# Three single-pass products of halves for the q, k and v projections, with the low half made by VectorE

## The diff under test

Wq, Wk and Wv are split once, ahead of the rows, into a high half rounded to fp32r and a low half (the rest), by VectorE. The transposed input is split in each step: ScalarE writes the high half from PSUM, and VectorE subtracts it from the same PSUM bank to make the low half. Its place in VectorE's list is between the mask add and the maximum. Each fp32 product becomes three products of fp32r operands, high by high, low weight by high input, high weight by low input. The function `soft` is cut in two, `masked` and `maxima`. The raw weights land in buffers that the rows use later, and some routing tiles move to memory that the rows use otherwise.

```diff
-                xnT = sbr("xnT", [P, KC, ST])
-                wq_sb, wk_sb, wv_sb = (sbr(n, [P, KC, C]) for n in ("wq_sb", "wk_sb", "wv_sb"))
+                xT_high, xT_low = (sbr(n, [P, KC, ST], F32R) for n in ("xT_high", "xT_low"))
+                wq_hl, wk_hl, wv_hl = ([sbr(f"{n}_{part}", [P, KC, C], F32R) for part in ("high", "low")]
+                                       for n in ("wq", "wk", "wv"))
...
                     need(pe, xnT_done, q.index)
+                    need(pe, xT_low_done, q.index)
                     four_transposes(ps_p[0], xn[:, q.par]).then_inc(xT_ready, 1)
...
                     need(pe, xnT_done, q.index + 1)
-                    for bank, wt, taken, ready in ((1, wq_sb, q_done, q_ready), (2, wk_sb, k_done, k_ready)):
+                    terms = [(0, xT_high, c) for c in range(KC)] + [(1, xT_high, c) for c in range(KC)] + [
+                        (0, xT_low, c) for c in range(KC)]
+                    for bank, wt, taken, ready in ((1, wq_hl, q_done, q_ready), (2, wk_hl, k_done, k_ready)):
                         need(pe, taken, q.index)
-                        for m in range(KC):
-                            for c in range(KC):
+                        for k, (part, x_, c) in enumerate(terms):
+                            if bank == 1 and k == 2 * KC:
+                                need(pe, xT_low_done, q.index + 1)
+                                settle(pe)
+                            for m in range(KC):
                                 last = nc.tensor.matmul(ps_p[bank][:, ST * m:ST * m + ST],
-                                                        wt[:, c, P * m:P * m + P], xnT[:, c, :],
-                                                        start=(c == 0), stop=(c == KC - 1))
+                                                        wt[part][:, c, P * m:P * m + P], x_[:, c, :],
+                                                        start=(k + m == 0), stop=(k == 3 * KC - 1 and m == 1))
                         last.then_inc(ready, 1)
                     need(pe, v_done, q.index)
-                    for t in range(TT):
-                        for c in range(KC):
-                            last = nc.tensor.matmul(ps_p[3][:, C * t:C * t + C], xnT[:, c, P * t:P * t + P],
-                                                    wv_sb[:, c, :], start=(c == 0), stop=(c == KC - 1))
+                    for k, (part, x_, c) in enumerate(terms):
+                        for t in range(TT):
+                            last = nc.tensor.matmul(ps_p[3][:, C * t:C * t + C], x_[:, c, P * t:P * t + P],
+                                                    wv_hl[part][:, c, :], start=(k + t == 0),
+                                                    stop=(k == 3 * KC - 1 and t == 1))
                     last.then_inc(v_ready, 1)
...
-                    nc.scalar.activation(xnT[:, :, :].rearrange("p c t -> p (c t)"), ps_p[0][:, :], ACT.Copy
+                    nc.scalar.activation(xT_high[:, :, :].rearrange("p c t -> p (c t)"), ps_p[0][:, :], ACT.Copy
                                          ).then_inc(xnT_done, 1)
...
+            for (high, low), raw in ((wq_hl, xn[:, 0]), (wk_hl, xn[:, 1]), (wv_hl, xb_st[:, 0])):
+                nc.vector.tensor_copy(high[:, :, :], raw).then_inc(rows_split, 1)
+            dve.wait_ge(rows_split, 3)
+            for (high, low), raw in ((wq_hl, xn[:, 0]), (wk_hl, xn[:, 1]), (wv_hl, xb_st[:, 0])):
+                nc.vector.tensor_tensor(low[:, :, :], raw, high[:, :, :].bitcast(F32), ALU.subtract
+                                        ).then_inc(rows_split, 1)
...
                 if s.valid:
-                    soft(s.index, 0, r_sc, r_max)
+                    masked(s.index, 0, r_sc)
+                q = s.plus(2)
+                if q.valid:
+                    need(dve, xnT_done, q.index + 1)
+                    need(dve, v_ready, q.index)
+                    settle(dve)
+                    nc.vector.tensor_tensor(xT_low[:, :, :].rearrange("p c t -> p (c t)"), ps_p[0][:, :],
+                                            xT_high[:, :, :].rearrange("p c t -> p (c t)").bitcast(F32),
+                                            ALU.subtract).then_inc(xT_low_done, 1)
+                if s.valid:
+                    maxima(s.index, r_sc, r_max)
```

More of the change, by code:

```diff
@@ L172, in metaformer_kernel @@
         prob_s = sb("prob_s", [P, 2, CT])
-        rl = sb("rl", [P, RT, E])
-        rp = sb("rp", [P, RT, E])
-        r_eq = sb("r_eq", [P, RT, E])
         r_cum = sb("r_cum", [P, RT, E])
-        r_oh = sb("r_oh", [P, E, RT])
-        r_pos = sb("r_pos", [P, E, RT])
-        r_big = sb("r_big", [P, E, RT])
         r_mx = sb("r_mx", [P, RT])
@@ L195, in metaformer_kernel @@
         t_count = sb("t_count", [P, E])
-        t_over = sb("t_over", [P, E, CHUNKS])
         t_chunks = sb("t_chunks", [P, E])
         t_base = sb("t_base", [P, E])
-        t_from = sb("t_from", [P, TABLE, E])
         t_expert = sb("t_expert", [P, TABLE])
@@ L267, in metaformer_kernel @@
             lg_st = sba("lg_st", [P, 2, TT, E])
+            rl = sba("rl", [P, RT, E])
+            rp = sba("rp", [P, RT, E])
+            r_eq = sba("r_eq", [P, RT, E])
+            r_oh = sba("r_oh", [P, E, RT])
+            r_pos = sba("r_pos", [P, E, RT])
+            r_big = sba("r_big", [P, E, RT])
+            t_over = sba("t_over", [P, E, CHUNKS])
+            t_from = sba("t_from", [P, TABLE, E])
         w1x = [sb(f"w1x{n}", [P, 2 * HALF + FB], F32R) for n in range(2)]
@@ L307, in metaformer_kernel @@
         stat1, eps1, rstd1, xn_ready, xb_ready = (sem(n) for n in ("stat1", "eps1", "rstd1", "xn_ready", "xb_ready"))
-        xT_ready, xnT_done = sem("xT_ready"), sem("xnT_done")
+        xT_ready, xnT_done, xT_low_done = sem("xT_ready"), sem("xnT_done"), sem("xT_low_done")
+        rows_split = sem("rows_split")
         q_ready, k_ready, v_ready = sem("q_ready"), sem("k_ready"), sem("v_ready")
@@ L398, in _ @@
         def _(sp):
-            for dst, src in ((wq_sb, wqT), (wk_sb, wkT), (wv_sb, wvT), (wo_sb, woT), (gw_sb, gate_w)):
-                sp.dma_start(dst[:, :, :], src.rearrange("(c p) n -> p c n", p=P)).then_inc(consts, 16)
+            for dst, src in ((xn[:, 0], wqT), (xn[:, 1], wkT), (xb_st[:, 0], wvT), (wo_sb[:, :, :], woT),
+                             (gw_sb[:, :, :], gate_w)):
+                sp.dma_start(dst, src.rearrange("(c p) n -> p c n", p=P)).then_inc(consts, 16)
             for dst, src in ((bq_sb, bq), (bk_sb, bk)):
@@ L962, in _ @@
             dve.wait_ge(made, 5)
+            for (high, low), raw in ((wq_hl, xn[:, 0]), (wk_hl, xn[:, 1]), (wv_hl, xb_st[:, 0])):
[4 more added lines that the diff above has]
+                                        ).then_inc(rows_split, 1)
+            dve.wait_ge(rows_split, 6)
             dve.wait_ge(r_ready, 5)
@@ L984, in link, with masked @@
                 dve.wait_ge(chain, linked())
-            def soft(turn, m, sc, mx):
+            def masked(turn, m, sc):
                 need(dve, s_ready, turn + 1)
@@ L993, in soft, with maxima @@
                     masks[:, m, :, :].unsqueeze(2).broadcast_to([P, 4, LINES, 64]), ALU.add).then_inc(s_taken, 1)
+            def maxima(turn, sc, mx):
                 dve.wait_ge(s_taken, turn + 1)
@@ L1143, in by_columns @@
                 if s.valid:
-                    soft(LAST + s.index, 1, c_sc, c_max)
+                    masked(LAST + s.index, 1, c_sc)
+                    maxima(LAST + s.index, c_sc, c_max)
                 q = s.plus(-4)
@@ L1376, in by_rows @@
                     inverse_deviation(0, TT, stat1, q.index, 1e-6, eps1, rstd1)
+            pool.wait_ge(rows_split, 6)
             straight_steps(3, 0, by_rows)
```

## What the kernel has to compute

```python
# x: (8, 64, 64, 256) fp32; Wq, Wk, Wv: (256, 256) fp32; 8 heads of 32
x_ = ln_c(x)                                   # layer norm over the channels
q = x_ @ Wq.T + bq
k = (x_ @ Wk.T + bk) * 32 ** -0.5
v = x_ @ Wv.T + bv
lepe = depthwise_conv_5x5(v) + blepe
attn_w = softmax(einsum('bhqnd,bhknd->bhnqk', qr, kr) + mask_w)   # along each row
v1 = einsum('bhnqk,bhknd->bhqnd', attn_w, vr)
attn_h = softmax(einsum('bqwnd,bkwnd->bwnqk', qr, kr) + mask_h)   # along each column
out = einsum('bwnqk,bkwnd->bqwnd', attn_h, v1) + lepe
x = x + out @ Wo.T + bo
x = x + ffn_top1_of_8_experts(layer_norm(x))   # 256 -> 1024 -> 256, relu
```

## The kernel as it stood

| | |
|---|---|
| Median of 3 runs | 4888.87 us (4887.21 to 4895.04) |
| The profiled execution's own time | 4882.21 us |
| Its span in the profile | 4880.5 us |
| TensorE matmuls (PE), share of the span | 86% |
| TensorE weight loads (PEld) | 77% |
| VectorE (DVE) | 68% |
| ScalarE (ACT) | 54% |
| GpSimd (POOL) | 44% |

### Its profile

How to read it: one execution, slowest core, us unless ns; L and a number is a source line. 1 busy time by engine, 2 the same in 40 slices (tenths; PEclk the granted TensorE clock), 3 DMA queues, 4 the chain that set the end, 5 groups by cost and what they waited for, 6 DMA issues and landing times.

```text
span 4880.5 us, 136792 instructions
## 1 busy us (share of the span) xinstructions
PE 4196.9 (86%) x53840; PEld 3754.3 (77%) x53840; DVE 3327.4 (68%) x6277; ACT 2614.5 (54%) x6569; POOL 2167.2 (44%) x2266
## 2 busy tenths in 40 slices
PE   7999999999877668878877785499999999999996
PEld 6878778878666657777777774498898898988996
DVE  5767666767522228777888796377777777777776
ACT  4767666767622227666656673254454454544552
POOL 2222222222000005567666676456565565655665
PEclk9999999999888879988888897799999999999998
DMA  6767767777567767666556653122313313132000
GB/s 174 209 197 208 197 197 200 205 199 209 176 195 242 224 203 206 184 184 186 170 129 180 188 127 105 59 76 74 109 48 109 108 48 112 46 107 102 13 0 1
DMA packets 808436, 696.24 MB, mean 143 GB/s; under 512 B 384440, under 2 KB 756560, under 8 KB 799424
## 3 DMA queue, kind: packets, MB, share of 16 engines
q1 hardware_dynamic: 615488, 510.49, 35.9%
q0 software_dynamic: 60288, 144.59, 8.6%
q10 hardware_dynamic: 132096, 33.56, 3.1%
HBM read 645.79 MB, written 292.67 MB: 192 GB/s over the span
## 4 chain that ended last, share of the span: by engine, by line
PE 59%; issue 11%; DVE 10%; DMA 7%; POOL 6%; ACT 4%; SPq 2%; ACTq 1%; DVEq 0%; POOLq 0%
PE ps_t L794 12%; PE ps_s L777 11%; PE ps_p L655 9%; PE ps_s L595 4%; PE ps_t L607 4%; PE ps_p L662 4%; DMA tok_g<-slot_table,slots_of 3%; PE ps_p L687 3%; PE ps_p L719 3%; PE ps_s L687 2%; PE ps_p L627 2%; ACT r_q L848 2%; POOL slot_table L1358 2%; PE ps_t L619 1%; PE ps_t L687 1%
## 5 line engine op out<-in xcount | busy, mean ns | idle before, releaser
L794 PE MATMUL ps_t<-w2x,h_high 128*128 128x256 f32 x4544 | 844.6, 287 | 26.5 <-DVE h_low L1256 26.5
L794 PEld LDWEIGHTS ps_t<-w2x,h_high 128*128 128x128 f32 x4544 | 716.9, 193 | 40.1 <-DVE h_low L1256 33.8
L794 PE MATMUL ps_t<-w2x,h_low 128*128 128x256 f32 x2272 | 646.0, 284 | 0.0
L934 ACT ACTIVATE h_raw<-ps_s,w1x 128x512 f32<-128x512 f32 x568 | 390.9, 688 | 451.8 <-PE ps_s L777 435.0
L777 PE MATMUL ps_s<-fT_high,w1x 128*128 128x512 f32 x2272 | 619.0, 394 | 6.8 <-issue 4.3
L1256 DVE TENSOR_TENSOR h_low<-h_raw,h_high 128x512 fp32r<-128x512 f32 x568 | 383.5, 687 | 338.0 <-ACT h_high L937 338.0
L817 ACT ACTIVATE c_ex<-c_sc,c_max 128x64 f32<-128x64 f32 x2048 | 502.6, 334 | 119.2 <-issue 72.1
L817 ACT ACTIVATE r_ex<-r_sc,r_max 128x64 f32<-128x64 f32 x2048 | 503.0, 335 | 46.0 <-DVE r_max L996 43.4
L777 PEld LDWEIGHTS ps_s<-fT_high,w1x 128*128 128x128 f32 x2272 | 423.0, 188 | 101.3 <-issue 8.1
L1445 POOL DMA_INDIRECT xg<-out,tok_g x300 | 314.9, 1050 | 401.8 <-DVE yo L1244 217.7
L1373 POOL TENSOR_TENSOR xb_st<-x_in,bo_sb 128x512 f32<-128x512 f32 x128 | 163.7, 1279 | 643.5 <-DMA x_in<-in_x 643.5
(11 more groups left out here) (168 smaller groups left out, 9593.1 us busy)
## 6 DMA issues: line engine op xcount, KB each, us to landing
band<-in_bands SPq DMA_DIRECT2D x64, 768.0 KB, 4.3
v_rows<-v_st SPq DMA_DIRECT2D x256, 132.0 KB, 2.9
v_in<-v_rows SPq DMA_DIRECT2D x128, 264.0 KB, 3.4
x_in<-in_x SPq DMA_DIRECT2D x128, 256.0 KB, 3.9
xb_rows<-xb_st SPq DMA_DIRECT2D x256, 128.0 KB, 3.5
q_cols<-r_q SPq DMA_DIRECT2D x128, 256.0 KB, 3.0
k_cols<-r_k SPq DMA_DIRECT2D x128, 256.0 KB, 3.7
lepe_rows<-big ACTq DMA_DIRECT2D x64, 512.0 KB, 7.7
```

What stands on the lines that cost most here:

```text
L794: last = nc.tensor.matmul(ps_t[:, C * i:C * i + C], x_[:, f, rows], w2_hl[par][w_][:, f, :], start=(k == 0), stop=(k == 3 * FB - 1))
L934: nc.scalar.activation(h_raw[:, f, :], ps_s[:, f % 2, :], ACT.Relu, bias=b1_sb[par][:, f:f + 1]).then_inc(relu_done, 1)
```

## A guess before measuring

The prediction took the rows' loop through the exponentials as the new limit: steps go from about 9.5 to 9.7 us, 19 to 26 us over 128 steps, less a few at image boundaries; 4906 us, range 4868 to 4950.

## On the chip

Slower: a run takes 1.2% more time than it did.

The changed kernel takes 4947.1 us (median) against 4888.04 us for the kernel before: a ratio of 1.012, 95% interval 1.0106 to 1.0134, so it is slower by about 59 us. Three of its four runs lie between 4942.92 and 4947.56 us, and the fourth, 5663.72 us at a granted clock of 0.675, was disturbed: it is in the median of all four but not in the ratio, and without it the median is 4946.63 us. The profiled execution took 4947.56 us, with a span of 4945.8 us.

A forecast was written before the change was run, and what follows sets the result against it.

The forecast's parts named there:

- the sign: Whole kernel: forecast slightly slower, with chances 0.55 slower, 0.23 within 0.2% and 0.22 faster.
- the loop: Rows: scores, mask add, maximum, exponentials, transposes, next scores; about 8.9 us without the subtraction, 9.58 us with it.
- TensorE's part: Rows: 36 single-pass products at 0.12 us replace 5.42 us by about 4.3; TensorE's path falls from 9.47 to 8.4 us.
- the transposes of the exponentials: Rows, on TensorE: 0.87 us of the loop, ahead of 1.09 us for the next scores.
- The subtraction: Rows, VectorE, between mask add and maximum: adds 0.69 us to the loop, priced from a like-sized operation out of PSUM.
- the negation after the maximum: Rows, VectorE: 0.76 instead of 0.17 us in about a fifth of steps, 0.13 us in the mean, giving 9.71 us.
- TensorE would not wait for the low half: Rows: the low half is ready before TensorE wants it, after eight high products; no time added.
- The rows' total: Rows: 128 steps, each 0.15 to 0.2 us longer, make 19 to 26 us.
- the image boundaries: Rows: stretches with granted clock 0.87 to 0.91, where shorter products matter, give back a few us.
- The fear that the gaps would lower the clock: Rows: a new gap of over 1 us before the transposes may lower the clock elsewhere; widens the range upward.

## Looking back

### Why the prediction was right on the sign and the loop, and too low on the whole

**The main cause, shown.** VectorE's subtraction for the low half of the input stands between the mask add and the row maximum, on the loop from the scores through the exponentials to the next scores. That loop now sets the rows. With the subtraction taken out of the changed kernel (its products then read the high half again, and the low half's correction is missing) the step is 9.07 us and the rows last 1199.0 us; with it, 9.70 us and 1288.1 us. The fp32 kernel's rows last 1258.1 us. So the single-pass products, with nothing on VectorE to pay for, save 59 us in the rows, and the subtraction where it stands costs 89 us. Put alone into the fp32 kernel it makes 4923.07 us of 4888.64 us. Put behind the maxima in the changed kernel, it leaves 4895.65 us of 4947.1 us. The rows are about half of the whole loss: of the 65 us between the two profiled runs they make 30, the new start of a large buffer makes 18, and 15 in the columns stay unexplained.

**TensorE's part was priced well.** The prediction took 0.12 us for each single-pass product, from the expert stage, 4.3 us for 36 in place of 5.42 us. In the changed kernel's chain of waits (start us, us, what) each twelve of them took 1.45 us, 0.12 us each:

```profile
699.89 1.45 PE ps_p L666 x12
701.34 1.44 PE ps_p L673 x12
```

The Trainium skill, in "FP8 and Floating Point Precision", section "TensorE Precision Notes", says that a true fp32 product makes four passes through the array. The trace agrees: eight fp32 products of 256 columns took 3.69 us, 0.46 us each, 3.8 times the 0.12 us of a single-pass one. Three single-pass products in place of one fp32 product thus save a fifth to a quarter of its time, no more.

**The loop was named, and sized a little short.** The prediction summed the loop to 8.9 us without the subtraction and 9.58 us with it. Measured in an ordinary step: 9.07 and 9.70 us. The term that was short is that of the transposes of the exponentials. It was taken as 0.87 us, from steps in which TensorE comes to them straight from its products; behind a wait for the exponentials they took 1.09 us, and smaller gaps elsewhere gave back a part of the 0.22 us. The subtraction was priced by VectorE's addition of v's bias, which has the same size (the prediction calls it a subtraction), at 0.69 us, and took that. The prediction then added 0.13 us in the mean for the negation behind the maximum, which is long in a fifth of the steps, and came to 9.71 us. That mean is to be held against the measured mean and not against the ordinary step: outside the five image boundaries where a step takes 14 to 16 us, 117 steps took 9.85 us each in the changed kernel, and 9.57 us in the fp32 one. The long negations were as many as before (26 and 24 of 128), but the steps with one took 0.31 us more than the others in the fp32 kernel and 0.69 us more in the changed one, as they now lie on the loop in full. The prediction also foresaw that TensorE would not wait for the low half; here it did not.

**The rows' total was too low.** The prediction took 0.15 to 0.2 us a step, 19 to 26 us, less a few for the image boundaries, and its total of 4906 us is 17 us above the kernel before. The rows grew by 30.0 us: 0.28 us in each of the 117 steps is 33 us, and the ten steps at these boundaries gave back 3 us (132.6 us before, 129.6 us after), as foretold. The fear that the gaps would lower the clock did not come true: from 300 to 1200 us the granted clock, which is the higher of its two levels (2.4 GHz) for most of that time, has a mean of 0.98 before and 0.97 after.

**What failed is that the sum stopped at the rows.** It had no term for the later stages, whose code is the same. They grew by 39 us. That the measured time still lies 3 us inside the stated range (4868 to 4950 us) is luck: the range had been widened upward for a lower clock in the rows, which did not come.

- The convolution, 13.1 us, and the first 5.3 us of the columns. The change moves eight routing tiles, and all that lies behind them in a partition starts elsewhere, the large buffer `big` too. It lay 128 bytes past a multiple of 256 and now lies 224 bytes past one. The results of the convolution are stored from it by 64 DMAs, some 131,000 packets of 256 bytes in all, and ScalarE's queue issues the last 16 of these stores before it makes the first exponentials of the columns: 44.24 us before, 48.69 us after. With 32 unused bytes ahead of it, so that it starts at a multiple of 256, the convolution took 430.7 us in place of 459.7, those 16 stores 39.20 us, and the whole kernel 4915.19 us in place of 4947.1; the same bytes in the fp32 kernel put it 160 past, and the convolution took 461.8 us in place of 446.6, the stores 48.99 us.
- The rest of the columns, 14.9 us. This is not explained. From the first exponential to the last, all four kernels with the new products took 1186.2 to 1191.1 us, and all four with the fp32 products 1167.0 to 1171.3 us, at any start of `big`. Two of these, one of each kind, had every tile of the columns at the same address: 1188.8 and 1168.1 us. So it goes with the new products, whose longer list of instructions lies ahead of the columns', and not with the addresses. In 950 us of the columns TensorE waited 61.8 us for v's rows in the one with the new products and 35.6 us in the other, but that wait does not explain it alone: over the first 1195 us of the columns it was 71.4 us there and only 54.1 us in the kernel without the subtraction, whose columns took longest (1191.1 us). One more thing goes with the two kinds: the queue that loads instructions moved 174 packets during the columns in each of the four with the new products, and 169 in each of the other four, though the columns' code is the same. Whether that is the cause, no run tried.
- The experts' 5.9 us are within what the other kernels show: 1710.9 to 1717.4 us in six, against 1707.6 us in the one profile of the fp32 kernel.

With the large buffer at a multiple of 256 bytes in both, the fp32 kernel takes 4862.07 us and the changed one 4915.19 us. So 53 us belong to the new products and their subtraction: about 30 us in the rows, and most of the rest in the columns.

### What to carry to other kernels

Before a product is made cheaper, sum the next loop behind it as carefully as the first: here it stood 0.4 us behind a 9.47 us step, and the operation that the cheaper product needed was put on it. Price its pieces as they run behind a wait, and count the rare long ones in full once the loop is the limit. A helper's work belongs behind what the critical chain waits for on that engine, even where its own reader then waits a little: moving it behind the maxima was worth 51 us. With the large buffer left at its old start that variant would by estimate stand at about 4876 us, some 10 us below the fp32 kernel (4895.65 less the 15 us that its convolution and the 5 us that the stores behind it took more); it was not run. And when a change moves tiles, look at where the buffers of small DMA packets start, since 32 bytes ahead of one moved this kernel by 14 to 32 us. A change that is to be judged by such small differences is best compared with the buffer at the same start in both kernels.

### What the runs showed of the hardware

The start of the buffer in SBUF went with the time of the 256-byte DMA packets stored from it. The packets' time (share of the queue times 16 engines times span, by 132096 packets) was 16.6 ns at a start on a multiple of 256 bytes, 18.3 ns at 128 past, 21.4 ns at 160 past and 22.8 ns at 224 past. The convolution took 431, 447, 462 and 460 us in these. The other kernels agree: at 128 past the fp32 kernel with the subtraction has the same 3.1% of the queue and 446.5 us, and at 224 past the two other kernels with the new products have 3.8% and 3.9%, and 461.5 and 460.9 us. The Trainium skill, in "DMA: Bandwidth & Descriptors", section "How a descriptor splits into AXI transactions", says that a descriptor that does not start at a multiple of 256 bytes has its first transaction start at the boundary below, and the bytes ahead of its start cost beats of 32 bytes although unused. By that rule 256 bytes cost 8 beats on a boundary, and 12, 13 and 15 at 128, 160 and 224 past it (an estimate from that section). The traces agree in the order of the four and not in the size: the time grows by 10%, 29% and 37%.

VectorE's negation of the 16 maxima takes 0.17 us, and at times 0.6 to over 1 us. Each of the long ones (over 0.4 us) ended within 0.1 us of the end of GpSimd's addition that makes `xb_st`: all 24 in the fp32 kernel's rows, all 26 in the changed kernel's, and all 3 in the kernel without the subtraction. In the kernel before (start us, us, engine, what):

```profile
722.25 1.27 POOL L1373 TENSOR_TENSOR xb_st<-x_in,bo_sb 128x512 f32<-128x512 f32 x1 [3.95 <-DMA x_in<-in_x]
...
722.79 0.76 DVE L996 TENSOR_SCALAR r_max<-r_max 128x16 f32<-128x16 f32 x1
```

They end at 723.52 and 723.55 us. It looks as if the negation had waited for GpSimd's addition; no run moved that addition to test it.

The eight transposes of the exponentials took 0.87 us of the chain right behind products (702.78 us in the changed kernel) and 1.09 us out of a wait (712.25 us in the same kernel).
